# Four node pipelines with smaller square-root groups, and a table of records cleared in half-size pieces

## The edit

Two things are changed. The clearing writes 220 pieces of two records a partition instead of 110 of four; piece `i` waits for group `9*i//10 + 1` instead of `2*i + 1`, so that the last waits for group 198 instead of 219. In the node pipelines the square roots are taken over groups of two, two, and then three tiles (nine groups) instead of 5, 5, 5, 5, 3 and 2 (six groups). The inversion comes two steps after a group's last tile instead of one; tiles are normalised three or four steps after they are measured instead of five. Between the filter layers VectorE adds the own part of a tile at the start of its step instead of after the normalisation. The loops get the steps that this needs.

```diff
--- before.py
+++ after.py
@@ -644,10 +644,10 @@
 
             return (i,) if 0 <= i < NT else ()
 
-        GROUPS = ((0, 5), (5, 10), (10, 15), (15, 20), (20, 23), (23, NT))
+        GROUPS = ((0, 2), (2, 4)) + tuple((a, a + 3) for a in range(4, NT, 3))
         ends_at = {z - 1: j for j, (a, z) in enumerate(GROUPS)}
         group_of = [j for j, (a, z) in enumerate(GROUPS) for t_ in range(a, z)]
-        normed_in = [t_ + 5 if t_ < 20 else 24 if t_ < 23 else 25 for t_ in range(NT)]
+        normed_in = [t_ + 3 if t_ < 4 else t_ + 4 for t_ in range(NT)]
 
         def due(s):
 
@@ -800,7 +800,7 @@
                 with nc.Block() as block:
                     @block.tensor
                     def _(pe):
-                        for s in range(NT + 3):
+                        for s in range(NT + 5):
                             for t_ in tiles(s):
                                 wait(pe, x_ready, t_ - 3)
                                 at = slice(t_ * P, (t_ + 1) * P)
@@ -818,12 +818,12 @@
                     def _(dve):
                         if not to_output:
                             clear_dve(dve)
-                        for s in range(NT + 1):
+                        for s in range(NT + 4):
                             for t_ in tiles(s):
                                 dve.wait_ge(turned_back, t_ + 1)
                                 nc.vector.scalar_tensor_tensor(x[:, t_, :], x[:, t_, :], 2.0, back[t_ % 4][:, 0:C], ALU.mult, ALU.add).then_inc(x_ready, 1)
-                            if s - 1 in ends_at:
-                                invert(dve, ends_at[s - 1])
+                            if s - 2 in ends_at:
+                                invert(dve, ends_at[s - 2])
                             for t_ in tiles(s):
                                 measure(dve, t_)
                             if not to_output:
@@ -897,7 +897,7 @@
                     raw_sv = sb(sc, f"raw_sv_{n}", [P, NV, NV])
                     raw_vs = sb(sc, f"raw_vs_{n}", [P, NV, NV])
                     if scatter_beside:
-                        EMPTY = 4
+                        EMPTY = 2
                         empty_d = sb(sc, "empty_d", [P, EMPTY, WD])
                         empty_zero, empty_ready, cleared_d = sem("empty_d_zero"), sem("empty_d_ready"), sem("rec_d_cleared")
                     if streamed:
@@ -956,7 +956,7 @@
                             if scatter_beside:
                                 sp.wait_ge(empty_ready, 1)
                                 for i in range(T // EMPTY):
-                                    sp.wait_ge(agg_done, 2 * i + 1)
+                                    sp.wait_ge(agg_done, 9 * i // 10 + 1)
                                     sp.dma_start(rec_d[0:P * T, :].rearrange("(p t) w -> p t w", t=T)[:, i * EMPTY:(i + 1) * EMPTY, :],
                                                  empty_d[:]).then_inc(cleared_d, 16)
                                 sp.wait_ge(cleared_d, 16 * (T // EMPTY))
@@ -1587,7 +1587,9 @@
                     @block.vector
                     def _(dve):
                         clear_dve(dve)
-                        for s in range(-1, NT + 3):
+                        for s in range(-1, NT + 7):
+                            for t_ in due(s - 3):
+                                own_on_vector(dve, t_)
                             for t_ in tiles(s):
                                 dve.wait_ge(gated, t_ + 1)
                                 wait(dve, x_ready, t_ - 3)
@@ -1602,14 +1604,12 @@
                             for t_ in tiles(s):
                                 dve.wait_ge(z_ready, 2 * (t_ + 1))
                                 nc.vector.tensor_tensor(x[:, t_, :], x[:, t_, :], z[t_ % 4][:], ALU.add).then_inc(x_ready, 1)
-                            if s - 1 in ends_at:
-                                invert(dve, ends_at[s - 1])
+                            if s - 2 in ends_at:
+                                invert(dve, ends_at[s - 2])
                             for t_ in tiles(s):
                                 measure(dve, t_)
                             for t_ in due(s):
                                 normalise(dve, t_)
-                            for t_ in due(s - 3):
-                                own_on_vector(dve, t_)
                             for t_ in tiles(s):
                                 combine(dve, t_)
                             if s in ends_at:
@@ -1652,7 +1652,7 @@
 
                     @block.vector
                     def _(dve):
-                        for s in range(-1, NT + 1):
+                        for s in range(-1, NT + 2):
                             for t_ in tiles(s + 1):
                                 dve.wait_ge(post, t_ + 1)
                                 nc.vector.tensor_scalar(over[:, t_:t_ + 1], pO[t_ % 4][:, 161:162], 1.0, None, ALU.max).then_inc(over_ready, 1)
```

## The computation

```python
edge_index = jnp.stack([src, dst])
x = _layernorm(x + L0(x, edge_index, edge_attr_4, ...))          # tensor product layer
x = _layernorm(x + L1(x, src, dst, edge_attr_4, edge_attr_64, ...))  # filter layer, gated
x = _layernorm(x + L2(x, src, dst, edge_attr_16, edge_attr_4, ...))  # filter layer, mean
x = _layernorm(x + L3(x, edge_index, edge_attr_4, ...))          # tensor product layer
# in each: msg = f(x[src], edge); agg = segment_sum(msg, dst, N); upd = g(x, agg)
def _layernorm(x, axis=-1, eps=1e-05):
    m = jnp.mean(x, axis=axis, keepdims=True)
    v = jnp.var(x, axis=axis, keepdims=True)
    return (x - m) / jnp.sqrt(v + eps)
```

## Where the time went without the edit

| | before |
|---|---|
| median of 3 runs | 4334.73 us (4330.71 to 4338.13) |
| profiled execution | 4326.76 us, span 4324.9 us |
| mean granted TensorE clock | 0.937 of full speed |
| TensorE busy | 3662.1 us (85%) |
| VectorE busy | 3056.6 us (71%) |
| GpSimd busy | 2635.3 us (61%) |
| ScalarE busy | 1942.5 us (45%) |
| queue of plain DMAs (q1) / of indirect ones (q0) | 32.6% / 20.4% of 16 engines |

### Profiler output for the unedited kernel

How to read it: one execution, slowest core, us unless ns; L and a number is a source line. 1 busy time by engine, 2 the same in 40 slices (tenths; PEclk the granted TensorE clock), 3 DMA queues, 4 the chain that set the end, 5 groups by cost and what they waited for, 6 DMA issues and landing times. The chain is left out here.

```text
span 4324.9 us, 86211 instructions
## 1 busy us (share of the span) xinstructions
PE 3662.1 (85%) x25282; PEld 2701.8 (62%) x25282; DVE 3056.6 (71%) x7135; ACT 1942.5 (45%) x6926; POOL 2635.3 (61%) x2685
## 2 busy tenths in 40 slices
PE   0699049999789999899888789999997999978988
PEld 0366048999722223688888668888877999942223
DVE  9533147777557777498898548888886777757878
ACT  0477036666410000477777436666645666630000
POOL 5777777777567776377777226666667777720002
PEclk9999579999999999599999869999998999999998
DMA  2477045555767775255555313333344222289996
GB/s 60 141 268 264 18 120 181 177 182 178 134 210 235 233 234 193 77 149 145 146 148 141 37 40 84 81 82 82 82 53 100 68 68 68 69 122 216 216 211 169
DMA packets 382799, 593.06 MB, mean 137 GB/s; under 512 B 143272, under 2 KB 308834, under 8 KB 377266
## 3 DMA queue, kind: packets, MB, share of 16 engines
q1 hardware_dynamic: 265762, 386.63, 32.6%
q0 software_dynamic: 115760, 204.34, 20.4%
q10 hardware_dynamic: 1120, 0.17, 0.0%
HBM read 394.31 MB, written 196.58 MB: 137 GB/s over the span
## 5 line engine op out<-in xcount | busy, mean ns | idle before, releaser
L1118 PE MATMUL psa<-oh,msg 128*128 128x128 f32 x8800 | 1061.8, 280 | 288.2 <-ACT msg L1021 226.8
L1118 PEld LDWEIGHTS psa<-oh,msg 128*128 128x128 f32 x8800 | 1022.0, 195 | 323.9 <-issue 251.3
L1405 POOL DMA_INDIRECT rowb<-h_rows,recb x880 | 887.8, 1009 | 396.9 <-issue 231.0
L1535 PE MATMUL psa<-oh,cm 128*128 128x128 f32 x7920 | 995.7, 282 | 85.4 <-ACT cm L1434 58.0
L1535 PEld LDWEIGHTS psa<-oh,cm 128*128 128x128 f32 x7920 | 927.3, 194 | 161.9 <-issue 142.0
L1434 ACT ACTIVATE cm<-cm,recb 128x160 f32<-128x160 f32 (+1 forms) x2640 | 819.3, 390 | 188.4 <-DVE cm L1473 178.4
L976 POOL DMA_INDIRECT rowb<-in_x,recs x440 | 450.1, 1023 | 146.7 <-issue 122.5
L976 POOL DMA_INDIRECT rowb<-h_rows,recs x440 | 426.5, 969 | 142.7 <-issue 132.8
L452 POOL DMA_INDIRECT rec_d<-stage,pos_d x391 | 378.7, 968 | 170.7 <-issue 115.2
L281 POOL DMA_INDIRECT rec_s<-small_rec_s,pos_s x391 | 394.4, 1009 | 126.7 <-issue 126.7
L1061 DVE TENSOR_TENSOR msg<-rowb,recs 128x384 f32<-128x384 f32 x440 | 245.4, 558 | 284.0 <-DMA rowb<-h_rows,recs 146.7
(11 more groups left out here) (272 smaller groups left out, 4854.2 us busy)
## 6 DMA issues: line engine op xcount, KB each, us to landing
rec_d<-empty_d SPq DMA_DIRECT2D x110, 588.0 KB
rec_lin<-rowsb SPq DMA_DIRECT2D x39, 1470.0 KB
stage<-rec_lin SPq DMA_DIRECT2D x65, 882.0 KB
recb<-rec_d SPq DMA_DIRECT2D x220, 230.0 KB
xsb<-x_turned SPq DMA_DIRECT2D x140, 336.0 KB, 10.9
xsb<-x_turned SPq DMA_DIRECT2D x224, 168.0 KB, 11.3
recb<-rec_d SPq DMA_DIRECT2D x220, 70.0 KB
rowb<-h_rows,recb POOLq DMA_INDIRECT x880
```

The source lines that it names most:

```text
L1118: last = nc.tensor.matmul(b[:, q * P:(q + 1) * P], m[:, k, q * P:(q + 1) * P], o[:, k, :], start=(k == 0), stop=(k == TPG - 1), skip_group ...
L1405: pool.indirect_dma_start(rowb[slot][:, k, :], None, h_dram, bass.IndirectOffsetOnAxis(recb[slot][:, k, IDX:IDX + 1].bitcast(U32), 0)).the ...
L1535: last = nc.tensor.matmul(b[:, q * P:(q + 1) * P], m[:, k, MB + q * P:MB + (q + 1) * P], o[:, k, :], start=(k == 0), stop=(k == TPG - 1), ...
```

## On the chip

The edit hardly moved the run time (-0.4%).

The kernel after takes 4321.19 us (median of six runs, 4315.15 to 4327.58); the kernel before takes 4335.73 us beside it (six runs, 4330.05 to 4341.67). The medians are 14.5 us apart; the ratio is 0.996 with a 95% interval of 0.9944 to 0.9976, which is 10 to 24 us faster. Executions of one and the same kernel differ by more than that: 35 runs of the kernel before, taken for the experiments, lie between 4316 and 4355 us. The two profiled executions happen to be equally long (4326.83 and 4326.76 us), so their spans say nothing about the change; their stages do.

A forecast was written before the change was run, and what follows sets the result against it. DMA was taken to bound the empty groups ending the first loop. Clearing -15, denser clearing +1, GpSimd pipelines -3, between the filters +4, pipeline before it -0.5: -13.5 us, so 4321 us, range 4311 to 4334.

The forecast's parts named there:

- The main cause: End of the first loop, empty groups bound by DMA: clearing gone from there by group 198, about 15 us saved.
- a row of the same kernel priced it: Last eighteen groups: 53.8 us in the last layer's loop without clearing, 69.3 us in the first; nearly all the difference goes.
- twelve or so clearing pieces: First loop's empty tail: about twelve of the 110 clearing pieces were said to fall into it.
- The step that all empty records gather the same row: First loop's last groups: no edges, only empty records gathering one row, with the kernel bound by DMA there.
- The charge for a denser clearing elsewhere (1 us): Other groups of the first loop: 11% more clearing traffic, charged 1 us.
- The way to slower: Clearing queue: half-size packets taking as long each double its 29.4% share, gathers come late, about 4350 us; slower 0.08.
- the largest term among them: Pipeline between the filter layers: one more tile in the TensorE-VectorE alternation and nine roots instead of six, about +4 us.
- After the filters: Pipeline normalising on GpSimd: a first group of two tiles starts its chain about 1.5 us earlier.
- the last pipeline: The other pipeline normalising on GpSimd: chain starts about 1.5 us earlier, 3 us in both.
- Adding the own part: Between the filter layers: normalisation stays behind VectorE's 4.95 us wait for products, so adding the own part first frees nothing.
- The first pipeline: Pipeline before the one between the filter layers: filled by TensorE, -0.5 us.

## Review

### Why the prediction was right

**The main cause.** The clearing of the wide records moved out of the stretch where DMA is full. In the first loop the last groups hold only empty records, and in the kernel before the last eighteen intervals between additions took 69.3 us while clearing pieces were still written; in the kernel after they take 53.75. VectorE's wait for gathered rows in these intervals fell from 33.6 us to 18.1, which is the whole difference. The granted clock fell in the old stretch too (0.66 to 0.85 in slices of ten microseconds from 1145 us on, 1.00 after), but VectorE waited for matmuls only 0.7 us there and 0.9 after, so rows were what it lacked. With whole pieces that merely end by group 197, and nothing else changed, the kernel was 14 us faster (ratio 0.9967, 0.995 to 0.9984); with the new pipelines alone it was not faster (1.0003, 0.9989 to 1.0017). The measured gain of the whole change is 14.5 us.

**The size was right because a row of the same kernel priced it.** The prediction took the last layer's loop, which has the same empty groups and no clearing, as the measure of what would be left (53.8 us), and got 15 us. The loop after the change came within 0.1 us of that measure, and two other kernels whose clearing ends early took 53.6 and 52.6 us. The prediction counted twelve or so clearing pieces in the stretch; nine were issued in it, but its sum doesn't use the count. That the forecast total, 13.5 us, lies so near the measured 14.5 is more than the interval of 10 to 24 us can show.

**The step that all empty records gather the same row was argued from the code, and a run showed it.** When the records pointed to different rows, the eighteen intervals fell to 45.7 us in the first loop and 44.0 in the last layer's, and the kernel was 31.7 us faster than before while it cleared to the very end. So the empty groups were slow because of the one row, and the clearing cost what it did because it shared the DMA engines with those gathers: beside clearing pieces, between 1140 and 1180 us of the kernel before, a gather packet held an engine for 654 ns (890 packets took 91.0% of 16 engines for 40 us), without any in the last layer's loop for 532. The change takes the clearing away from the bad stretch; the stretch itself stays, with DMA at 0.91.

**The charge for a denser clearing elsewhere (1 us) was not visible.** The first 200 intervals between additions took 519.4 us before and 520.2 after, and 516.6 to 518.6 in three other profiles with whole pieces to the end. The way to slower, that packets of half the size cost as much each, does not happen: half the size, spread over the same groups, raised the queue's share from 29.4% to 31.1%, not to 59%. The rows of a half piece are 2352 bytes; the Trainium skill ("DMA: Bandwidth & Descriptors", Specifications) gives 512 bytes as the least transfer for line rate, and the trace agrees with it as far as these two sizes go.

**The pipelines came out near zero in sum, as forecast, but the largest term among them is not confirmed.** With the new pipelines alone the kernel lay between 5 us faster and 7 us slower than before. After the filters the profiled execution was 1.4 us shorter (forecast 1.5), in the last pipeline 0.9 us shorter (forecast 1.5: GpSimd's chain starts 1.73 us sooner behind the first update, and a gap of 0.80 us after four tiles takes part of it back). Between the filter layers it was 3.5 us longer (143.9 beside 140.4; forecast 4), but that agreement is luck as far as the profiles go: in the six profiles with the old pipelines this stretch takes 138.2 to 145.2 us, and both with the new ones (143.7 and 143.9) lie inside. What the forecast left out is TensorE's clock. Two steps of this pipeline in the kernel before, at full granted clock (2.4 GHz) and at half of it (1.2 GHz):

```profile
2438.97:2443.32 4.35, 2.99 (x16) 2.39 (x16) 1.60 (x7) 1.05 (x3) 0.52 (x1) 1.00 0.08 23
2518.68:2525.57 6.89, 5.52 (x16) 4.44 (x16) 1.93 (x9) 1.05 (x3) 0.52 (x1) 0.50 0.04 12
```

The same 16 matmuls take 2.99 us or 5.52 and the step 4.35 us or 6.89, and how many steps fall on each level differs from execution to execution: the stretch begins at the full clock, with TensorE busy throughout steps of 1.63 us, and drops to half some steps after its work has thinned out to 2.99 us of 4.36. Adding the own part (a tile's mapped values, added back to it) first freed nothing: it still starts right behind a normalisation (2523.60 us behind 2523.25 in the trace), now as the first work of the next step, and VectorE then waits 4.96 us for the products, as it did at the same clock before (4.95). The first pipeline was forecast 0.5 us shorter and was 0.2 longer. Nine roots instead of six mean 18 table loads of 1.28 us on ScalarE instead of 12 between the filters. The Trainium skill ("ScalarE: Activation LUTs", What ACT_TABLE_LOAD costs) gives 1283 ns for the load and the trace agrees; the 1380 ns of drain that it adds for every switch don't show here, where the root starts 0.01 us after its load ends.

**What stays open.** In the profiled executions the first filter loop took 621.0 us after the change and 606.1 before, which hides the whole gain in that pair. With a clearing that runs to the end it scatters (606.1 and 611.7 us in two executions of the kernel before; 616.5 with the new pipelines alone, 617.0 with empty records that gather different rows, 617.6 with half pieces to the end). In the three kernels whose clearing ends early it took 620.5, 621.0 and 623.3 us, the three longest of the eight. One profile of most kernels does not tell scatter from a small effect of the earlier clearing on a later loop. The new clearing alone made the kernel 11 us faster (5 to 18 by its interval) and its own loop 16 us shorter (574.0 us, against 587.7 to 592.1 in the three profiles with the old clearing): that leaves room for such an effect and doesn't show it.

### What to carry to other kernels

Padding slots that all point at one address aren't free: a stretch of padding can be the only part of a loop bound by DMA, so look at the end of a loop in its own windows and move background transfers out of it, or spread the padding's indices over the table, which here gave 31.7 us where moving the clearing gave 14.5.

The same price is still paid elsewhere in this kernel. The last eighteen intervals of the first filter loop take 60.0 us before and 60.5 after, where other stretches of eighteen take 45 to 52. A gather packet held an engine for 426 ns there and for 106 in the middle of that loop (the queue of indirect DMAs from 2380 to 2420 us and from 2200 to 2240 us, 40 us each, of the kernel before):

```profile
q0 software_dynamic: 950, 1.59, 63.2%
```

```profile
q0 software_dynamic: 1392, 2.38, 23.1%
```

The empty wide records carry index 0 as well, and the run with spread indices changed only the small records of the product layers; its filter loop still ended with 60.9 us. Spreading the wide ones too might bring some 10 us: an estimate from these intervals, which no run tested.

The best price for removing a load is a stretch of the same kernel that does the same work without it. And moving an operation to the front of an engine's step gains nothing when the next step's wait on another engine comes right behind it.

### What the runs showed of the hardware that was not expected

Gathering one row repeatedly cost 4.8 times the DMA engine time of gathering different rows: over 25 us the same 720 packets and 1.23 MB held the 16 engines for 95.8% of the time, 532 ns a packet, or for 20.1%, 112 ns a packet. Whether the repeats within one gather or those between gathers cost this, no run here tells.

The length of the first filter loop goes with the time that one gather's issue takes on GpSimd; which of the two makes the other, no run shows. The group of the gathers among the instructions by line, between 1785 and 2425 us, in the kernel before and then in the one with whole pieces that end early (busy us and mean ns, then idle time before and its releasers):

```profile
L1405 POOL DMA_INDIRECT rowb<-h_rows,recb x440 | 463.7, 1054 | 166.9 <-issue 118.8 <-DMA recb<-rec_d 42.4 <-DVE cm L1473 5.6
```

```profile
L1405 POOL DMA_INDIRECT rowb<-h_rows,recb x440 | 481.2, 1094 | 167.0 <-issue 119.8 <-DMA recb<-rec_d 40.8 <-DVE cm L1473 6.4
```

440 issues at 40 ns more make 17.6 us; the loop was 17.1 us longer (623.25 and 606.11). In the six other executions the mean lies between 1070 and 1089 ns and the loop between 611.7 and 621.0 us, in the same order. What makes an issue slower in one execution than in another, no run here tells.
